# Full attention with fewer, wider key tiles for one segment, and value tiles of 17 columns a head

**Profiler page.** How to read it: one execution, slowest core, us unless ns; L and a number is a source line. 1 busy time by engine, 2 the same in 40 slices (tenths; PEclk the granted TensorE clock), 3 DMA queues, 4 the chain that set the end, 5 groups by cost and what they waited for, 6 DMA issues and landing times. The chain is left out here.

```text
span 641.2 us, 11843 instructions; the slowest of 8 cores (627.8 to 641.2 us)
## 1 busy us (share of the span) xinstructions
PE 552.1 (86%) x4330; PEld 332.9 (52%) x4330; DVE 424.6 (66%) x1602; ACT 299.0 (47%) x532; POOL 160.4 (25%) x239
## 2 busy tenths in 40 slices
PE   3799649999999999999999997789982488999697
PEld 2467324444555555555555554567551266666475
DVE  4575849999788789787667631553641869872652
ACT  1344114555666666666776664233340043445242
POOL 2345211101202412212213667223450000000233
PEclk9799859999999999999999998789995679999899
DMA  8479969970180000000000000000469571000001
GB/s 233 100 172 142 107 124 173 189 183 11 39 231 2 3 1 3 1 1 2 2 2 3 3 3 1 1 1 0 52 115 149 138 191 39 4 2 4 1 17 65
DMA packets 36347, 40.23 MB, mean 63 GB/s; under 512 B 11182, under 2 KB 30110, under 8 KB 36162
## 3 DMA queue, kind: packets, MB, share of 16 engines
q1 hardware_dynamic: 35138, 39.31, 30.4%
q0 software_dynamic: 1152, 0.17, 0.2%
HBM read 26.91 MB, written 9.12 MB: 56 GB/s over the span
## 5 line engine op out<-in xcount | busy, mean ns | idle before, releaser
L933 ACT ACTIVATE full_probs<-full_pS 116x696 f32<-116x696 f32 (+4 forms) x320 | 186.0, 628 | 123.2 <-PE full_pS L861 103.4
L947 DVE TENSOR_REDUCE full_maxes<-full_pM 116x1 f32<-116x444 f32 (+7 forms) x261 | 145.4, 592 | 26.8 <-PE full_pM L823 25.1
L823 PE MATMUL full_pM<-full_k_local,full_q_local 117*116 117x401 bf16 (+10 forms) x352 | 118.2, 348 | 2.3 <-DVE full_maxes L956 1.4
L877 PE MATMUL full_pO<-full_probs,v_far 116*32 116x348 f32 (+4 forms) x1280 | 107.7, 408 | 0.2
L861 PE MATMUL full_pS<-full_q_local,full_k_local 120*116 120x348 bf16 (+4 forms) x512 | 104.3, 282 | 3.0 <-ACT full_probs L933 2.6
L956 DVE CUSTOM_DVE_ANT_0 masked<-full_pM,mask_wide 116x380 bf16<-116x380 f32 (+9 forms) x160 | 83.3, 528 | 28.5 <-issue 27.0
L823 PEld LDWEIGHTS full_pM<-full_k_local,full_q_local 117*116 117x116 bf16 x352 | 43.7, 129 | 66.4 <-DVE full_maxes L947 36.0
L861 PEld LDWEIGHTS full_pS<-full_q_local,full_k_local 120*116 120x116 bf16 (+1 forms) x512 | 63.3, 131 | 22.6 <-ACT full_probs L933 12.1
L1343 DVE CUSTOM_DVE_ANT_0 band_masked<-band_pM,mask_q 128x256 bf16<-128x256 f32 (+1 forms) x138 | 48.8, 404 | 14.4 <-issue 13.4
L1332 ACT ACTIVATE band_probs<-band_pS 128x1024 f32<-128x1024 f32 (+2 forms) x40 | 37.5, 941 | 43.4 <-PE band_pS L1268 43.1
L1227 PE MATMUL band_pM<-band_k_op,band_q_op 96*128 96x256 bf16 (+1 forms) x138 | 28.2, 301 | 18.3 <-DMA band_k_op<-k_parts 17.7
(11 more groups left out here) (200 smaller groups left out, 830.6 us busy)
## 6 DMA issues: line engine op xcount, KB each, us to landing
band_q_op<-q_parts SPq DMA_DIRECT2D x18, 145.0 KB, 3.3
band_k_op<-k_parts SPq DMA_DIRECT2D x18, 145.0 KB, 3.3
full_k_local<-k_parts SPq DMA_DIRECT2D x12, 200.5 KB
full_k_local<-k_parts SPq DMA_DIRECT2D x6, 401.0 KB
proj_a_xt<-in_L_attn_a_x SPq DMA_DIRECT2D x4, 512.0 KB, 10.7
full_q_local<-q_parts SPq DMA_DIRECT2D x24, 72.5 KB
full_q_local<-q_parts SPq DMA_DIRECT2D x12, 145.0 KB
q_parts<-proj_b_parts SPq DMA_DIRECT2D x4, 348.0 KB, 7.2
```

What stands on the lines that cost most here:

```text
L823: pe.matmul(bank[0:QW, 0:p.width], queries(s, h, p.tile * QW, QW, rows), keys(h, p.key, p.width, rows), start=True, stop=True).then_inc(ri ...
L877: mm = pe.matmul(pO[VW * h:VW * (h + 1), unit.lo:unit.width], v_sb[0:rows, unit.tile, g * HG + h], probs[0:rows, u % 2, h, unit.lo:unit.wi ...
L933: act.activation(probs[0:rows, u % 2, 2 * pair:2 * pair + 2, unit.lo:unit.width], pS[0:rows, pair, :, unit.lo:unit.width], ACT.Exp).then_i ...
L947: dve.reduce_max(out, bank[0:QW, 0:p.width], AX.X).then_inc(ring_read, 1)
```

**Timings so far.**

- time, median of 3 runs: 646.26 us (641.98 to 648.47)
- profiled execution, its time: 643.04 us
- span of its slowest core: 641.2 us (627.8 to 641.2)
- TensorE (PE) busy: 552.1 us, 86%
- VectorE (DVE) busy: 424.6 us, 66%
- ScalarE (ACT) busy: 299.0 us, 47%
- score matmuls, lines 861 and 865: 104.3, 27.3 and 27.3 us in three groups
- value matmuls, line 877: 107.7 us, 1280 records
- matmuls for the maxima, line 823: 118.2 and 26.8 us in two groups
- reductions of the maxima, line 947: 145.4 us, 261 of them, 592 ns each
- first and last value matmul begin at: 97.7 and 392.7 us
- first matmul for the maxima begins at: 68.7 us

**Reference program.**

```python
x = x + full_attention(layernorm(x))   # causal, ALiBi bias, 16 heads of 16, T = 2048, C = 256, B = 4
x = x + ffn(layernorm(x))              # receptance gate, relu squared, token shift
x = x + band_attention(layernorm(x))   # windows of 64 and their neighbours
x = x + ffn(layernorm(x))

# full_attention
scores = q @ k.T / sqrt(16) - dist * slope[h], -inf where key > query
out = softmax(scores) @ v, heads joined, @ Wo.T
```

**Patch.** Segment 1 no longer takes the 444 keys of its front part in four tiles of 111 and the 580 keys of segment 0 in five tiles of 116, but all 1024 in eight tiles of 128. Segment 0 and the diagonal keep their tiles, so the list of key tiles grows from 18 to 22, and the values of the 580 rows of segment 0 are projected twice, in two tilings. A unit of segment 1 is gone in each of its two chunks in each group. The pieces for the maxima keep their cuts, and are spread over the remaining units by the same rule. The value tile has 17 columns a head in place of 32, the matmul writes 17 of each 32 partitions of `pO`, and VectorE clears `pO` once after its first piece.

```diff
 def fill_values(eng, tiles):
-    eng.memset(tiles[:, :, :, D:D + 1], 1.0)
-    return eng.memset(tiles[:, :, :, D + 1:VW], 0.0)
+    op = eng.memset(tiles[:, :, :, D:D + 1], 1.0)
+    return eng.memset(tiles[:, :, :, D + 1:], 0.0) if tiles.shape[3] > D + 1 else op
...
-KEY_TILES = [(i * FAR_WIDTH, FAR_WIDTH) for i in range(2 * FAR_TILES)] + [(FAR + i * QW, QW) for i in range(QT)]
-
-FIRST_TILE = (2 * FAR_TILES, FAR_TILES, 0)
+WHOLE_TILES = (FAR_PART + QSEG) // P
+OWN_TILE = FAR_TILES + WHOLE_TILES
+KEY_TILES = ([(i * FAR_WIDTH, FAR_WIDTH) for i in range(FAR_TILES)] +
+             [(FAR_PART + i * P, P) for i in range(WHOLE_TILES)] + [(FAR + i * QW, QW) for i in range(QT)])
+
+FIRST_TILE = (OWN_TILE, FAR_TILES, 0)
...
-        own = 2 * FAR_TILES + s * SEG_TILES + tile0
-        seen = list(range(FIRST_TILE[s], FAR_TILES if s == EXTRA else own + tiles))
+        own = OWN_TILE + s * SEG_TILES + tile0
+        seen = [range(OWN_TILE, own + tiles), [*range(FAR_TILES, OWN_TILE), *range(OWN_TILE + SEG_TILES, own + tiles)],
+                range(FAR_TILES)][s]
...
-        FILL_SPLIT = 9
+        FILL_SPLIT = len(KEY_TILES) // 2
...
-                    mm = pe.matmul(pO[VW * h:VW * (h + 1), unit.lo:unit.width], v_sb[0:rows, unit.tile, g * HG + h],
+                    mm = pe.matmul(pO[VW * h:VW * h + D + 1, unit.lo:unit.width], v_sb[0:rows, unit.tile, g * HG + h],
                                    probs[0:rows, u % 2, h, unit.lo:unit.width], start=unit.first, stop=unit.last)
...
             for at, p in enumerate(lead_pieces):
                 piece(lead_bank(at), at, p)
+                if at == 0:
+
+                    dve.memset(pO[:], 0.0)
...
-            v_far = sb("v_far", [P, len(KEY_TILES), H, VW], F32, values)
+            v_far = sb("v_far", [P, len(KEY_TILES), H, D + 1], F32, values)
```

**After the run.** Faster: a run takes 1.3% less time than it did.

The changed kernel takes 636.09 us (median) against 644.56 us for the kernel before, a ratio of 0.987 with a 95% interval of 0.983 to 0.9911: 8.5 us, or 1.3%, less. The forecast was 640.0 us: by its sum 5.8 us less than before, and half a microsecond more for the narrower value tiles. Medians are over all executions, and a few of these (two of the six of the changed kernel) were in a slower state of the chip, at a lower granted clock on some cores; ratios, and ranges in brackets such as the changed kernel's (634.18 to 637.13 us), leave them out. The kernel before, run 13 more times beside the experiments, took 642.15 us (639.06 to 645.03), 6.1 us more than the changed kernel.

A forecast was written before the change was run, and what follows sets the result against it. The prediction took TensorE to set the pace in segment 1. It summed -9.8 us for removed units, +3.5 for added values and +0.5 for the clear to -5.8, gave half a microsecond for narrower value matmuls, and predicted 640.0 us, between 635 and 645.5.

The forecast's parts named there:

- eight units fewer: Attention of segment 1: one unit removed in each chunk of its four turns, eight in all, on the path TensorE paces.
- the 9.8 us: Segment 1: time saved by removing four 348-query units at 1.47 us and four 232-query units at 0.98 us.
- The price of a unit: Segment 1, scaled by columns from measured records: 1.47 us for a 348-query unit, 0.98 us for a 232-query unit.
- the extra turns: Turns before segment 1, VectorE busy 44.20 of 45 us: the change was said to leave their units and pieces alone.
- The 17 columns: Value matmuls: the narrower stationary side may shorten them a little, given half a microsecond.
- 0.39 us: Value matmuls: possible time for eight records of 232 columns, four abreast, at the projection's rate, and not 0.53 us.
- The additions: Projection and output bank: +3.5 us for values of four more tiles, +0.5 us for clearing the bank.
- The clear: VectorE's chain of leading reductions: clearing the output bank's 512 columns costs +0.5 us.
- VectorE as the true limit: VectorE's three-bank ring holds segment 1's first three turns; only the last pays 2.4 us against 4.0 added: 648 us.
- The sum: Whole kernel: -9.8 + 3.5 + 0.5 = -5.8 us, before half a microsecond for the narrower stationary side.

The follow-up runs named there:

- 13 more runs: A count, not a run numbered 13: the kernel before, unchanged, run 13 more times beside the experiments, 642.15 us (639.06 to 645.03).

**Why the prediction was right on the sum, and which terms were off.**

**The main cause is the one forecast: segment 1 has eight units fewer on an engine that sets the pace.** A unit is one key tile against one chunk of queries, and segment 1 has four turns, one for each group of four heads. These four turns took 173.5 us before and 162.4 after. With the 17 columns alone they took 172.3, so the wider key tiles account for 9.9 of 11.0 us. The forecast had 9.8 us for them. TensorE was busy 98 to nearly 100% of every turn before and after, at the full granted clock, and a matmul streamed its query columns in the same time for 128 keys as for 111 or 116: two score matmuls of 348 queries took 0.30 us in the median with each. Taking one more key tile out shortened the turns by another 9.3 us.

**That the 9.8 us came out to a tenth is in part luck.** The price of a unit was read from two 348-query score matmuls that took 0.34 us to the next start, an interval longer than usual: the median was 0.30 and the mean 0.31. Two of 232 queries were scaled to 0.23 us and took 0.25 in the mean. The 348-query value step was scaled to 0.79 us and took 0.72, or 0.71 with 17 columns. With the means the sum is 4 x (0.62 + 0.71 + 0.50 + 0.52), 9.4 us. Counted on TensorE from each start to the next over the four turns, the tiles took 4.9 us from the score steps (forecast 4.5) and 4.85 us from the value steps (forecast 5.3).

The pieces for the maxima moved too, which the forecast left out. These are matmuls that each find the maxima over one stretch of keys, a turn ahead, and they are spread over the units by a rule that weighs units. With fewer units in segment 1 its four turns carry 236 pieces in place of 244: 62, 64, 60 and 50 in place of 63, 64, 63 and 54. Against the kernel with 17 columns alone these turns were 2.3, 2.1, 3.0 and 2.5 us shorter. The second, with its pieces unchanged, lost the least, and four such turns would make 8.5 us. The other 1.4 us may be the pieces that left, but the steps of all pieces together took only 0.3 us less, since those that stayed took longer (14.5 to 15.0 us in the second turn). No run moved pieces alone, so the split stays open.

Four of the pieces went to the extra turns (144 in place of 140) and four to segment 0. The forecast took the extra turns as left alone. There VectorE is nearly full, busy 76.1 of 80.0 us on the slowest core after. From the first score to the first turn of segment 1 they took 79.8 us, against 78.9 us on the cores of before that waited as long for their first maxima: +0.9 us. Segment 0, where TensorE has room, was 47.2 us in place of 47.8.

**The 17 columns** were given half a microsecond; the four turns alone lost 1.15 us. In the kernel with the 17 columns alone eight value records took 0.516 us in the median in place of 0.529, still far above 0.39 us, which is what four streams abreast would take at the projection's rate (16 records of 256 columns in 3.46 us). Most of that gap isn't the width of the stationary side. The four heads still ran abreast at 17 columns: one after another, at that rate, they would take 1.57 us. The Trainium skill, TensorEngine Tiling (Array Packing), Restrictions, asks that the active columns don't exceed the tile's limit; the trace agrees, with 17 columns in a tile of 32 as quick as 32.

**The additions** were sized right but for one. Eight value tiles in a row took 6.92 us in place of 3.46, as forecast, and the first matmul for the maxima began 3.4 us later in the mean of the cores. The clear took 0.48 us for 0.5. Missed was that a later end of the first turn's maxima puts their small transfer behind the big loads of keys and queries. Four of the eight cores had escaped that (0.6 to 1.7 us of wait), and after the change none did (6.5 to 7.8 us). With the big loads held back the first scores came 7.1 us earlier, which shows the queueing, but a wait of 2.2 to 3.7 us appeared at the second turn and only 2.2 us arrived at the end of the attention. The kernel before shows the same: the four cores with the short wait had their first scores 6.2 us earlier than the others and began segment 1 only 2.7 us earlier. The slowest core of before was already one that waited 7.3 us, so this term may count for less in the time than in the mean of the cores.

**VectorE as the true limit**, the way in which the time could have come out at 648 us, did not happen: it was busy 85 and 87% of the first two turns after the change, and they got shorter by 2.6 and 2.4 us. With one more tile out it was busy 89 and 90% and these two turns gave 1.6 and 1.9 us, where the other two gave 3.1 and 2.7; some of that difference is the four pieces that left the other two.

**The sum.** On cores 3 to 6 of before, which had the long wait as all have it now, the attention ended at 392.8 us, and after at 386.2: 6.6 us less, for a forecast of 5.8, or 6.3 with its half microsecond for the columns. By stages that is +3.1 for the projection, +1.0 from there to the first scores (half of it the clear), +0.9 in the extra turns, -11.0 in segment 1 and -0.6 in segment 0. In the mean of all cores it is 5.3 us less. The measured 8.5 us is more than either. The rest of the program, whose code is the same, took 1.8 us less in the mean, and the slowest core before was one of those that end the attention latest (393.1 us) while the slowest after ends it among the earliest (385.1). The kernel before itself took 642.15 us in 13 more runs and not 644.56, and against that the change is worth 6.1 us. So most of the excess over the sums goes with the sample of the kernel before; the interval of the ratio, 5.7 to 11.0 us, covers the 6.6 and both forecasts, and just misses the 5.3.

**What to carry to other kernels.**

Where TensorE sets the pace and the moving side is the queries, as here, partitions of the key tile are free up to the 128 tried: count tiles, and cut keys into tiles of 128 even if another part of the kernel needs its own cut and some values are projected twice. Here 3.5 us of extra projection bought 9.9 us. Price a step by the mean of many intervals of its kind and not by one, and when work is spread by a rule over the steps that are removed, ask where its pieces go. A small transfer that many wait for should be issued ahead of big loads. Holding back the loads for the first such transfer moved part of the wait to the next, and 2.2 of 7.1 us were left.

**What the runs showed of the hardware.**

- A bf16 weight load of 120 x 128 took 104 ns in the mean, 120 x 127 took 138 and 120 x 116 took 132. Over the 256 loads of segment 1 the 34 ns would make 8.7 us, and the turns showed 0.4 us: nearly all of the difference was hidden behind the matmuls. The Trainium skill, TensorE: Matmul & The Clock Gate, Weight-path perf modes, says that the fast weight load is on at 128 weights with a type other than fp32; the trace agrees, with 104 against 138 ns.
- An fp32 weight load of 17 columns took 95 ns and one of 32 took 108, and eight value records with them 0.516 and 0.529 us.
- A small transfer of maxima issued 3.4 to 4.5 us ahead of the big loads was waited for 0.6 to 1.7 us. Issued from 1.1 us ahead of them to 4.9 us behind them it was waited for 5.1 to 7.8 us.
